# Edge attention with symmetric scores: lower blocks turned from raw copies instead of multiplied

**Profile.** The page is one execution under the profiler, slowest core; times in us unless marked ns, Lnnn a source line. Parts: engine busy times, 40 slices in busy tenths (PEclk is TensorE's granted clock), DMA queues, the critical chain, the costliest instruction groups (busy, mean ns, idle before and its releaser), DMA issues. The chain is left out here.

```text
span 1131.5 us, 19470 instructions
## 1 busy us (share of the span) xinstructions
PE 1054.7 (93%) x6280; PEld 736.4 (65%) x6321; DVE 680.0 (60%) x2122; ACT 742.5 (66%) x1075; POOL 387.0 (34%) x468
## 2 busy tenths in 40 slices
PE   4788988787899999699999999999999999999998
PEld 4456655555577777377777777776566666666667
DVE  5688899777644353578888888763533333333236
ACT  4998888776565555367777777775666655556651
POOL 4123788877571505345555654111000000000000
PEclk9999999999999999899999999999999999999999
DMA  8978998622266664223223222210000000000001
GB/s 303 355 267 288 369 328 307 249 89 81 82 212 203 203 178 141 85 73 85 83 80 86 82 77 75 57 38 1 0 1 19 10 10 19 10 10 19 10 10 38
DMA packets 69142, 131.11 MB, mean 116 GB/s; under 512 B 9918, under 2 KB 30764, under 8 KB 68012
## 3 DMA queue, kind: packets, MB, share of 16 engines
q1 hardware_dynamic: 60268, 111.96, 29.4%
q0 software_dynamic: 8192, 16.79, 5.2%
q10 hardware_dynamic: 576, 1.05, 0.3%
HBM read 77.60 MB, written 52.17 MB: 115 GB/s over the span
## 5 line engine op out<-in xcount | busy, mean ns | idle before, releaser
L2295 PEld LDWEIGHTS eY<-Vo,dGW 128*128 128x128 f32 x1024 | 132.5, 191 | 54.1 <-issue 52.8
L541 POOL DMA_INDIRECT sorted_x<-V,AT_I x128 | 125.5, 980 | 55.6 <-issue 37.1
L730 PE MATMUL O<-Y,HS 128*128 128x512 f32 x256 | 128.0, 620 | 9.5 <-DVE Vo L1117 9.4
L2295 PE MATMUL eY<-Vo,dGW 128*128 128x128 f32 x1024 | 134.2, 276 | 0.1
L2278 PE MATMUL eU<-XTN,V 128*128 128x512 f32 x256 | 130.9, 593 | 0.9 <-PEq L2213 0.9
L1931 POOL DMA_INDIRECT W<-sorted_y,ROW_I x96 | 101.0, 1052 | 88.2 <-PE f_T L1991 69.8
L2286 PE MATMUL eU<-H,V 128*128 128x512 f32 x256 | 131.1, 594 | 0.0
L2465 DVE TENSOR_TENSOR dGW<-H,WBC 128x512 f32<-128x512 f32 x80 | 55.2, 692 | 124.9 <-PE eY L2295 124.8
L2010 PEld LDWEIGHTS f_O<-f_XN,f_PT 128*128 128x128 f32 x896 | 107.8, 192 | 25.3 <-issue 20.7
L2063 ACT COPY f_PT<-f_TP 128x512 f32<-128x512 f32 x128 | 68.7, 589 | 73.2 <-PE f_TP L2000 73.2
L2374 ACT ACTIVATE H<-eU,bn 128x512 f32<-128x512 f32 x128 | 99.5, 777 | 25.5 <-PE eU L2278 16.2
(11 more groups left out here) (307 smaller groups left out, 2037.6 us busy)
## 6 DMA issues: line engine op xcount, KB each, us to landing
XTN<-in_adj SPq DMA_DIRECT2D x64, 512.0 KB, 6.6
masks<-NMW SPq DMA_DIRECT2D x8, 2048.0 KB
f_MK<-masks SPq DMA_DIRECT2D x60, 256.0 KB, 2.8
sorted_y<-zero SPq DMA_DIRECT2D x39, 256.0 KB
NMW<-sorted_x SPq DMA_DIRECT2D x39, 256.0 KB, 2.7
sorted_y<-NMW SPq DMA_DIRECT2D x39, 256.0 KB, 2.6
X<-in_x SPq DMA_DIRECT2D x8, 512.0 KB, 6.8
out_x<-X SPq DMA_DIRECT2D x16, 256.0 KB, 2.3
```

Source lines behind the costliest of these rows:

```text
L541: g_.indirect_dma_start(sorted_x, bass.IndirectOffsetOnAxis(ap=AT_I[b % 2][:, kt:kt + 1], axis=0), XR[b % 2][:, t * P:(t + 1) * P], None). ...
L730: pe.matmul(O[:, h * HALF:(h + 1) * HALF], HS[:, g % 3, :], Y[:, g % 4, h * HALF:(h + 1) * HALF], start=False, stop=(c == NT - 1)).then_in ...
L2295: i = pe.matmul(Y[q][:, t * P:(t + 1) * P], GW[:, j % 2, t * P:(t + 1) * P], Vo[:, e * P:(e + 1) * P], start=(e == 0 and t == 0), stop=(e ...
```

**Timings so far.**

| what | before |
|---|---|
| time of the profiled execution | 1133.24 us |
| span | 1131.5 us |
| PE busy over the span | 1054.7 us (93%) |
| ACT, DVE busy over the span | 742.5 us (66%), 680.0 us (60%) |
| L2049 ACT relu, 128x1024 | x64, mean 1019 ns |
| L2055 ACT exponent, 128x1024 | x64, mean 1162 ns |
| L2063 ACT copy of turned probabilities, 128x512 | x128, mean 589 ns |
| L2099 DVE pass for Y, 128x1024 | x64, mean 1224 ns |
| L2095 DVE mask addition, 128x512 (500 to 765 us) | x55, mean 689 ns |

**Task.**

```python
def edge_score(a):                      # hidden: (8, 1024, 128), layer-normed x
    s = jnp.einsum('bid,bjd->bij', hidden * a, hidden)
    return jax.nn.leaky_relu(s, 0.2)
alpha = jnp.where(adj == 1, edge_score(a0), NEG_INF)
...
alpha = jax.nn.softmax(alpha, axis=-1)
return jnp.matmul(alpha, hidden)        # added to x
```

**Change tried.** An SBUF tile `RAW` of 28 blocks (128x128 each) is added. ScalarE copies the raw scores to the right of the diagonal block out of PSUM, in up to two pieces per tile (first half, second half), before the mask is added to them. In later tiles of the batch TensorE fills the blocks to the left of the diagonal by turning those copies, and multiplies only the columns from the diagonal on. The mask's product now follows both halves and waits for the copy of its half; in tiles 4 to 7 TensorE adds the mask to the second half too, and VectorE's addition is left out there. The second half's copy follows the relu in tiles 0 to 3, and precedes the exponent of the tile before in tiles 4 to 7.

```diff
+            def right(r, h):
+                return max(r + 1, 4 * h), 4 * h + 4
...
-                    pe.matmul(T[g % 2][:, 0:HALF], xta(b)[:, r * P:(r + 1) * P], xt(b)[:, 0:HALF], start=True, stop=False)
...
-                    pe.matmul(T[g % 2][:, 0:HALF], identb[:, :], mask(g)[:, 0:HALF], start=False, stop=True)
-                    pe.matmul(T[g % 2][:, HALF:N], xta(b)[:, r * P:(r + 1) * P], xt(b)[:, HALF:N], start=True, stop=True
-                              ).then_inc(t_ready, 1)
+                    def half(h):
+                        first = True
+                        for c in range(4 * h, min(r, 4 * h + 4)):
+                            pe.matmul(T[g % 2][:, c * P:(c + 1) * P], raw(c, r), ident[:, :], start=first,
+                                      stop=False, is_transpose=True)
+                            first = False
+                        if r < 4 * h + 4:
+                            lo = max(r, 4 * h)
+                            i = pe.matmul(T[g % 2][:, lo * P:(h + 1) * HALF], xta(b)[:, r * P:(r + 1) * P],
+                                          xt(b)[:, lo * P:(h + 1) * HALF], start=first, stop=(h == 1 or (g, 0) in raw_at))
+                            if (g, h) in raw_at:
+                                i.then_inc(raw_ready, 1)
...
+                        if (g, 0) in raw_at:
+                            pe.wait_ge(raw_kept, raw_at[g, 0])
+                        return pe.matmul(T[g % 2][:, 0:HALF], identb[:, :], mask(g)[:, 0:HALF], start=False, stop=True,
+                                         skip_group_check=(g, 0) in raw_at)
+
+                    if r > 0:
+                        pe.wait_ge(raw_kept, raw_at[g - r + min(r - 1, 3), int(r > 3)])
+                    half(0)
+                    if r > 0:
+                        pe.wait_ge(raw_kept, raw_at[g - 1, 1])
+                    half(1)
+                    i = bar()
+                    if r >= 4:
+                        if (g, 1) in raw_at:
+                            pe.wait_ge(raw_kept, raw_at[g, 1])
+                        i = pe.matmul(T[g % 2][:, HALF:N], identb[:, :], mask(g)[:, HALF:N], start=False, stop=True,
+                                      skip_group_check=True)
+                    i.then_inc(t_ready, 1)
...
+                def keep_raw(g, h):
...
+                    act.wait_ge(raw_ready, raw_at[g, h])
+                    nc.scalar.copy(RAW[:, at_:at_ + (hi - lo) * P], T[g % 2][:, lo * P:hi * P]).then_inc(raw_kept, 1)
...
+                    keep_raw(g, 0)
+                    if g % NT >= 4:
+                        keep_raw(g, 1)
                     if g >= 1:
                         prob(g - 1)
                     relu(g)
+                    if g % NT < 4:
+                        keep_raw(g, 1)
...
-                    v.tensor_tensor(R4[:, g % 2, HALF:N], R4[:, g % 2, HALF:N], mask(g)[:, HALF:N], ALU.add).then_inc(barred, 1)
-                    dve.wait_ge(barred, g + 1)
+                    if g % NT < 4:
+                        v.tensor_tensor(R4[:, g % 2, HALF:N], R4[:, g % 2, HALF:N], mask(g)[:, HALF:N], ALU.add
+                                        ).then_inc(barred, 1)
+                        dve.wait_ge(barred, g // NT * 4 + g % NT + 1)
+                    if (g, 1) in raw_at:
+                        dve.wait_ge(raw_kept, raw_at[g, 1])
```

More of the change, by code:

```diff
@@ L1856, in one_kind @@
             XNN = b20
+            RAW = tile("RAW", [P, NT * (NT - 1) // 2 * P])
             T = [ctx.enter_context(nc.psum_tensor(f"f_T{i}", [P, N], F32)) for i in range(2)]
@@ L1879, in one_kind @@
             barred = either("barred")
+            raw_ready, raw_kept = either("raw_ready"), either("raw_kept")
             tp_ps, pt_ready = ([either(f"{n}{h}") for h in range(2)] for n in ("tp_ps", "tp_read"))
@@ L1907, in one_kind, with raw @@
             assert len(nth) == len(uses) == 4 * B - 4
+            def raw(r, c):
+                at_ = (r * NT - r * (r + 1) // 2 + c - r - 1) * P
+                return RAW[:, at_:at_ + P]
+            def right(r, h):
+                return max(r + 1, 4 * h), 4 * h + 4
+            raw_at = {}
+            for g_ in range(G):
+                for h_ in range(2):
+                    if right(g_ % NT, h_)[0] < right(g_ % NT, h_)[1]:
+                        raw_at[g_, h_] = len(raw_at) + 1
             block = ctx.enter_context(nc.Block(no_gpsimd_drain=True))
@@ new lines, in bar @@
+                    def bar():
+                        if g == 0:
+                            pe.wait_ge(late_loaded, 16 * E // 2 * (len(late_loads) + 1))
+                        if g >= RING:
+                            pe.wait_ge(loaded[g % RING], 16 * (g // RING))
+                        if (g, 0) in raw_at:
+                            pe.wait_ge(raw_kept, raw_at[g, 0])
+                        return pe.matmul(T[g % 2][:, 0:HALF], identb[:, :], mask(g)[:, 0:HALF], start=False, stop=True,
+                                         skip_group_check=(g, 0) in raw_at)
@@ L2043, in copy_turned @@
                     nc.scalar.copy(dst, M[:, :]).then_inc(m_read, 1)
+                def keep_raw(g, h):
+                    if (g, h) not in raw_at:
+                        return
+                    r = g % NT
+                    lo, hi = right(r, h)
+                    at_ = (r * NT - r * (r + 1) // 2 + lo - r - 1) * P
+                    act.wait_ge(raw_ready, raw_at[g, h])
+                    nc.scalar.copy(RAW[:, at_:at_ + (hi - lo) * P], T[g % 2][:, lo * P:hi * P]).then_inc(raw_kept, 1)
                 def relu(g):
```

**Predicted.** TensorE was taken to bound the stage: -2.0 us a batch from turning less masks, +1.2 for second-mask waits, +0.8 to 2.0 for tile 4's stall, so 0 to +1.2. Over 8 batches +2 us was taken: 1137 us, range 1126 to 1145.

**After the run.** The kernel needs nearly the same time, 0.43% less.

The changed kernel takes 1130.32 us (median of 6 runs, 1129.03 to 1131.78) against 1134.90 us before (6 runs, 1134.46 to 1136.31): ratio 0.9957, 95% interval 0.9944 to 0.9970. It is 4.6 us faster, by the interval 3.4 to 6.4 us: small, and clear of noise. The profiled execution took 1131.78 us, its span is 1130.0 us.

The account below looks back on a forecast made before the run.

Parts of the forecast that it names:

- the prices: TensorE's queue: a 128-column block costs 0.21 us multiplied, 0.11 turned; a mask pass over 512 columns 0.22 us.
- the waits of the second mask: Tiles 4, 5 and 6: TensorE's second mask stalls about 0.5, 0.4 and 0.3 us for ScalarE's copy, 1.2 a batch.
- the wait of tile 4 for the copy behind tile 3's relu: TensorE in tile 4 stalls 0.8 us a batch, up to 2 where VectorE joins gathered rows.
- the loop of relu, VectorE's pass and exponent: ScalarE and VectorE: one round takes 4.5 us with handovers, and new copies in tiles 0 to 2 delay it further.
- The forecast's other side of the comparison: TensorE's time for tiles 1 to 3, put at 4.26 to 4.5 us, below the loop's 4.5.
- VectorE is not the limit: The mask additions removed from VectorE bring no gain, so the sum has no term for them.

**Why the prediction was wrong.**

The forecast was 1137 us, 2 us slower than before; measured were 1130.32 against 1134.90, 4.6 us faster. The range, 1126 to 1145, holds it; the direction was missed.

**The main cause.** TensorE bounds this stage (263.34 of 265 us busy before), and turning 28 of 64 blocks per batch instead of multiplying them saves it 20.9 us: with the copies, waits and masks of the change but all blocks multiplied, the kernel took 1151.21 us, against 1130.32. Of this the change gives back 5.4 us for four more mask products per batch on TensorE (that part alone took 1139.98 us against 1134.63), and 11.2 us for the copies and the waits for them (1151.21 against 1139.98). These three are steps of one path from before to after, so their sum is the measured difference by construction. What supports them is that the length of the stage alone, read from one profile of each kernel, gives nearly the same three steps, -21.4, +4.9 and +11.2 us, and that the prices in the trace come near them: 28 x 0.106 x 8 is 24 us for the turning, 8 x 0.86 is 6.9 for the masks, and 8 x 1.27 is 10.2 for the waits, with 0.7 more in the first batch. The turning comes out under its price mostly in the batches in which TensorE then waits for VectorE, and the masks where TensorE had been waiting anyway. That VectorE's additions were taken away is not the cause: with them alone gone the kernel got slower, and with them kept beside the turned blocks it took 1124.28 us.

**What held: the prices.** The forecast took 0.21 us for a multiplied block and 0.11 for a turned one, read from starts in the queue. In the trace after, four turned blocks take 0.44 us. It took 0.22 us for a mask product; with four more of them and nothing else but VectorE's additions changed, the third batch got 0.86 us longer.

**What held: the waits of the second mask.** The mask's product on the second half must wait until ScalarE has copied that half. The forecast put 0.5, 0.4 and 0.3 us in tiles 4, 5 and 6 of the eight of a batch, 1.2 us a batch. With the masks and waits but no turning, these tiles of the third batch take 5.34, 5.23 and 6.00 us instead of 4.81, 4.81 and 5.68: 0.53, 0.42 and 0.32 us, 1.27 together. That the order is to blame and not a lack of ScalarE time is shown by making the second half first in these tiles: 1122.23 us.

**What failed: the wait of tile 4 for the copy behind tile 3's relu.** The forecast took 0.8 to 2 us a batch for it, since the loop of relu, VectorE's pass and exponent was put at 4.5 us, longer than TensorE's tiles, and the new copies were to delay it further. In the trace after, in the fifth batch, the copy ends at 634.24 us and TensorE asks for it at 634.85: the wait is 0. In the first batch it is 0.27 us, in the others none is recorded. Without this term the same sum is -0.8 us a batch, and the third batch went from 38.49 to 37.69 us.

The loop was put too long. In the first tiles, where TensorE waits for it, its period is read from one relu to the next (L2049 before, L2102 after; start in us, duration in us), before and after:

```profile
464.72 1.02 ACT L2049 ACTIVATE f_R<-f_T 128x1024 f32<-128x1024 f32 x1 [11.95 <-PE f_T L1991]
469.00 1.00 ACT L2049 ACTIVATE f_R<-f_T 128x1024 f32<-128x1024 f32 x1
473.17 1.00 ACT L2049 ACTIVATE f_R<-f_T 128x1024 f32<-128x1024 f32 x1
```

```profile
468.43 1.02 ACT L2102 ACTIVATE f_R<-f_T 128x1024 f32<-128x1024 f32 x1 [1.45 <-remote]
472.70 1.00 ACT L2102 ACTIVATE f_R<-f_T 128x1024 f32<-128x1024 f32 x1
476.88 1.00 ACT L2102 ACTIVATE f_R<-f_T 128x1024 f32<-128x1024 f32 x1
```

It is 4.27 or 4.28 us once and then 4.17 or 4.18, with the raw copies as without them: the copies fit into ScalarE's idle time and delay nothing in the loop. The forecast had added the durations of neighbouring instructions. Read from start to start, exponent with its read-out takes 1.14 us until the relu (636.73 to 637.87), not the 1.36 taken. The Trainium skill, "ScalarE: Activation LUTs", section "What ACT_TABLE_LOAD costs", says that ACTIVATEs that follow each other overlap by about 93 ns; the trace agrees, with a relu shown as 1.00 us and the copy behind it starting after 0.90 (632.76 to 633.66). The forecast's other side of the comparison was off too: it put TensorE's tiles 1 to 3 at 4.26 to 4.5 us, but tiles 0 and 1 also hold a turn of other rows, so tiles 0 to 3 take 5.03, 4.92, 4.39 and 4.28 us, 18.6 together, where four rounds of the loop take 16.7 to 17.1. The loop has room to catch up before tile 4.

**What was left out.** By the sum without the failed term the kernel should have gained 6.4 us; it gained 4.6, and its stage 5.3 in the profile. By batches of the stage the gains are 0.42, 1.20, 0.80, 0.48, 0.48, 0.48, 0.28 and 0.80 us, and 0.41 after the last scores. So three places fall short of 0.8 us.

The first is the first batch, 0.38 us short. TensorE waits there for raw copies behind a relu, which is the kind of wait that the forecast feared for tile 4 (L2009 is a score product, L2096 the raw copy; idle time and its releaser in brackets):

```profile
468.34 0.81 PE L2009 MATMUL f_T<-XTN 128*128 128x384 f32 x2
469.98 1.12 PE L2009 MATMUL f_T<-XTN 128*128 128x512 f32 x2 [0.83 <-ACT f_RAW L2096]
...
474.23 1.47 PE L2009 MATMUL f_T<-XTN 128*128 128x512 f32 x2 [1.78 <-ACT f_RAW L2096]
```

From the stage's first product to its first sum pass 14.22 us before and 15.19 after, but the relus follow each other at the same pace in both, and tiles 4 to 7 of this batch win it back. The second is tile 3 of the fourth, fifth and sixth batch, 4.58 or 4.59 us where the third has 4.28. VectorE's four joins of the next batch's rows took 1.70 to 1.72 us in the tile before, against 1.11 in the third batch. In the fourth batch, the kernel after, VectorE's addition that empties the PSUM tile f_O (L2170) and TensorE's next sum with the features, which writes f_O (L2054):

```profile
593.59 0.35 DVE L2170 SCALAR_TENSOR_TENSOR X<-f_O,f_RZ,X 128x128 f32<-128x128 f32 x1
...
593.99 2.05 PE L2054 MATMUL f_O<-f_XN,f_PT 128*128 128x128 f32 x16
```

The mask's product before this sum started at 593.48 and fills 0.22 us, so TensorE was free at 593.70; it waited 0.3 us until VectorE had emptied f_O. The third is tile 2 of the seventh batch, 5.21 us: its joins took 2.99 us, and the trace shows TensorE idle for 0.88 us before the sum, released by the same addition; before the change this tile took 4.90.

The forecast said that VectorE is not the limit. That is so for its load, and not for its order once TensorE gets faster. With the turned blocks and the mask additions kept on VectorE in all tiles the kernel took 1124.28 us where TensorE's queue alone would have given 1113. In its profile 10 us are missing in the stage: 4.3 in tile 0 of seven batches, where TensorE waits for VectorE's norms or weighed rows; 1.1 in tile 3, almost all of it in the fifth and sixth batch, where it waits up to 0.84 us for the addition that empties f_O; 0.9 after the last scores, where it waits for the same addition; and 3.6 spread over tiles 4 to 7 at 0.4 us or less each. What makes the last part stays open.

**What to carry to other kernels.**

When an engine in fixed order hands something to another and needs it back in the same step, price the round trip (here the copy and about 0.26 us of handover: 0.20 from the product's last column at 636.15 to the copy's start at 636.35, and 0.06 from its end at 636.83 to the mask's product at 636.89) and look for work that can lie over it; here making the second half first in four of eight tiles was worth 8 us with no work saved (1122.23 against 1130.32). Price neighbours on a busy engine from start to start, not by their durations, above all where a loop's length decides who waits. And where an engine that bounds a stage gets faster, look at the order of those beside it: their short operations that free a buffer come next.

**What the runs showed of the hardware.**

An f32 turn of a 128x128 block by TensorE takes 0.109 us in a full queue at full granted clock (eight in 0.87), half of the 0.215 us of 128 columns of an f32 product (512 in 0.86), though each of its records shows 273 ns, as each of the two records of a 128x128 product does (276 ns). The page "TensorE: Matmul & The Clock Gate" of the Trainium skill, section "Part 4: PE-mode transpose", gives about 275 ns for a bf16 transpose of that size in a kernel; the trace agrees, for f32, on the length of a record, while the next one starts 0.109 us later, which is what the sum goes by.

TensorE does nothing for 6.4 us ahead of the stage (its first product shows "6.38 <-issue" before and after), and the stage begins at the lower of the clock's two levels, 1.2 and 2.4 GHz: the granted clock was 0.50 over 460.5 to 466.5 us before and 0.51 over 464.4 to 468.1 after. The two instructions of a product over 512 columns show 2.07 us there instead of 1.02. After the change it fell a second time: it was 1.00 over 468.2 to 474.8 us, where TensorE was busy for 3.71 of 6.60 us and idled for up to 1.78 us at a time, and 0.50 over 475.0 to 478.2. With the second half first, the same waits of 0.82 and 1.78 us stand in the first tiles, and the clock stayed at 1.00 from 471 us on. That second fall isn't what made the start longer: from the first product to the first sum that kernel took 15.40 us, the changed one 15.19. From 500 to 765 us the granted clock was 1.00 in all kernels of this study, the holes of 0.3 to 0.6 us per tile and single ones of up to 1.2 us notwithstanding.
